# A spectral convolution whose last stage moves x and the output in half tiles

## What was changed

The inverse stage loads and stores 16 columns of w at a time, the data of one step, in place of 32: 128 rows of 4 KB. The ring of four slots becomes eight half slots in the same addresses, each with its own pair of semaphores. The order stays: a store, the wait for the store before it, and the load of what is seven half tiles ahead. TensorE waits for a load at each step in place of at every second.

```diff
-SLOTS_3 = 4
+SLOTS_3 = 8
+HALF = TILE // 2
...
-            for j in range(SLOTS_3):
-                load(0, j, SLOTS_3)
+            def half_tile(t, b, d):
+
+                j = d // 2
+                hh, w0 = j % 2, j // 2 * TILE_W + d % 2 * (TILE_W // 2)
+                return t[bass.ds(b, 1), hh * P:(hh + 1) * P, w0:w0 + TILE_W // 2, :].rearrange("b h w c -> h (b w c)")
+
+            def half_slot(d):
+                return ring[:, d % SLOTS_3 * HALF:(d % SLOTS_3 + 1) * HALF]
+
+            def load_half(b, d):
+                sp.dma_start(half_slot(d), half_tile(x, b, d)).then_inc(x_in[d % SLOTS_3], 16)
+
+            for d in range(SLOTS_3):
+                load_half(0, d)
 
             def inverse(b, first, last):
-                for j in range(TILES):
-                    sp.wait_ge(added, b * UNITS + 4 * (j + 1))
-                    sp.dma_start(x_tile(out, b, j), slot(j % SLOTS_3)).then_inc(stored[j % SLOTS_3], 16)
-                    if (first and j == 0) or (last and j + SLOTS_3 - 1 >= TILES):
+                for d in range(STEPS):
+                    sp.wait_ge(added, b * UNITS + 2 * (d + 1))
+                    sp.dma_start(half_tile(out, b, d), half_slot(d)).then_inc(stored[d % SLOTS_3], 16)
+                    if (first and d == 0) or (last and d + SLOTS_3 - 1 >= STEPS):
                         continue
-                    before = (j - 1) % SLOTS_3
-                    n = TILES // SLOTS_3 * b + (j - 1) // SLOTS_3 + 1
-                    sp.wait_ge(stored[before], 16 * n)
-                    j2 = j + SLOTS_3 - 1
-                    load(b if j2 < TILES else b + 1, j2 % TILES, SLOTS_3)
+                    n = STEPS // SLOTS_3 * b + (d - 1) // SLOTS_3 + 1
+                    sp.wait_ge(stored[(d - 1) % SLOTS_3], 16 * n)
+                    d2 = d + SLOTS_3 - 1
+                    load_half(b if d2 < STEPS else b + 1, d2 % STEPS)
...
             def turn_x(Q, s, half):
 
-                j = s // 2
-                if s % 2 == 0 and half == 0:
-                    pe.wait_ge(x_in[j], 16 * (Q + 2 * NB + 1))
+                if half == 0:
+                    pe.wait_ge(x_in[s], 16 * (Q + 2 * NB + 1))
                 wait(pe, xt_in, 2 * (8 * Q + s) + half - 1)
-                base = j * TILE + s % 2 * 2 * UNIT
+                base = s * HALF
...
             def add_x(b, u):
-                j = u // 4
-                at = j % SLOTS_3 * TILE + u // 2 % 2 * 2 * UNIT + u % 2 * C
+                at = u // 2 % SLOTS_3 * HALF + u % 2 * C
```

More of the change, by code:

```diff
@@ L119, in spectral_conv @@
         even_image = ring[:, SLOTS * TILE:].bitcast(BF16)
-        bst_both = ring[0:BROWS, SLOTS_3 * TILE:].bitcast(BF16)
+        bst_both = ring[0:BROWS, SLOTS_3 * HALF:].bitcast(BF16)
         bst = [bst_both[:, W * C:], bst_both[:, 0:W * C]]
@@ L317, in _ @@
             for s in range(SLOTS_3):
-                sp.wait_ge(stored[s], 16 * TILES // SLOTS_3 * NB)
+                sp.wait_ge(stored[s], 16 * STEPS // SLOTS_3 * NB)
         @block.gpsimd
```

## The program it belongs to

```python
fft = jnp.fft.rfftn(points, axes=(1, 2))
modes = fft[:, idx1, :20, :]                       # 20 x 20 modes
modes = jnp.einsum('xyij,bxyj->bxyi', kernel, modes)
spec = spec.at[:, idx1, :20, :].set(modes)
ifft = jnp.fft.irfftn(spec, s=(H, W), axes=(1, 2))
return ifft + points @ w_lin.T + points
```

## Where the time went without the edit

| | before |
|---|---|
| median of 3 runs | 2479.93 us (2479.63 to 2483.06) |
| profiled execution, its own time | 2488.79 us |
| span of that profile | 2487.0 us |
| TensorE matmuls (PE) busy | 2121.1 us, 85% of the span |
| VectorE (DVE) busy | 1505.9 us, 61% |
| ScalarE (ACT) busy | 1434.0 us, 58% |
| DMA over the span | 820.53 MB, mean 330 GB/s |

### Its profile

One profiled execution on the slowest core, in us unless ns is written; L12 is line 12 of the kernel. 1 busy time (PEld: TensorE's weight loads), 2 busy tenths in 40 slices (PEclk: granted clock), 3 DMA queues, 4 the chain that ended last, 5 costly groups with the idle time before them and its releaser, 6 DMA issues.

```text
span 2487.0 us, 112483 instructions
## 1 busy us (share of the span) xinstructions
PE 2121.1 (85%) x47589; PEld 1552.8 (62%) x47589; DVE 1505.9 (61%) x2311; ACT 1434.0 (58%) x2501; POOL 575.6 (23%) x525
## 2 busy tenths in 40 slices
PE   5666767677665589999999999999999999999988
PEld 1332323233454277777778777777787787787766
DVE  0000000000277878888888888888888888888844
ACT  2232323233487667766767666676676676777733
POOL 0000000000100533333333333333333333333300
PEclk8998889888888599999999999999999999999989
DMA  9999999999642169999999999999999999999978
GB/s 394 420 420 421 420 420 420 421 420 421 213 97 54 68 233 338 343 329 341 335 331 340 336 331 342 329 346 327 334 341 334 330 345 329 343 340 340 345 276 330
DMA packets 163746, 820.53 MB, mean 330 GB/s; under 512 B 64787, under 2 KB 65293, under 8 KB 65293
## 3 DMA queue, kind: packets, MB, share of 16 engines
q1 hardware_dynamic: 163164, 818.76, 88.0%
q0 software_dynamic: 432, 0.21, 0.1%
HBM read 550.69 MB, written 268.44 MB: 329 GB/s over the span
## 4 chain that ended last, share of the span: by engine, by line
PE 55%; DMA 28%; issue 6%; DVE 6%; ACT 4%; SPq 1%; ACTq 0%; DVEq 0%; POOL 0%; POOLq 0%
DMA ring<-in_x 28%; PE bank L561 16%; PE bank L523 15%; PE bank L551 7%; PE bank L532 6%; PE bank L386 6%; DVE ring L907 2%; PE bank L419 2%; PE bank L402 2%; DVE brest L892 1%; DVE ring L897 1%; ACT ring L229 1%; SPq L249 1%; SPq L304 1%; ACT spec L216 1%
## 5 line engine op out<-in xcount | busy, mean ns | idle before, releaser
L342 POOL COPY copies<-spec 124x504 bf16 (+1 forms) x512 | 563.8, 1101 | 1139.9 <-PE bank L532 987.5
L907 DVE TENSOR_TENSOR ring<-bank,ring 128x512 f32<-128x512 f32 x1024 | 659.7, 686 | 269.3 <-PE bank L561 268.1
L719 ACT COPY xt<-bank 128x512 f32<-128x512 f32 x1024 | 607.8, 594 | 291.3 <-PE bank L523 255.0
L523 PE MATMUL bank<-ident,ring 128*128 128x128 f32 x4096 | 646.3, 280 | 48.9 <-DMA ring<-in_x 33.9
L561 PE MATMUL bank<-w_two,xt 64*64 64x64 f32 x32768 | 597.9, 221 | 5.8 <-issue 5.6
L561 PEld LDWEIGHTS bank<-w_two,xt 64*64 64x64 f32 x32768 | 526.7, 135 | 117.5 <-issue 117.5
L523 PEld LDWEIGHTS bank<-ident,ring 128*128 128x128 f32 x4096 | 473.5, 141 | 142.8 <-issue 55.9
L386 PE MATMUL bank<-ring,dft_h 128*32 128x512 f32 x2048 | 300.2, 721 | 195.7 <-DMA ring<-in_x 162.0
L729 ACT CAST b<-brest 126x512 bf16<-126x512 f32 x512 | 317.0, 619 | 240.0 <-DVE brest L892 240.0
L198 DVE COPY spec<-bank 128x336 f32<-128x336 f32 x64 | 47.7, 745 | 607.6 <-PE bank L402 602.6
L892 DVE SCALAR_TENSOR_TENSOR brest<-b,part,bank 126x512 f32<-126x512 bf16 x512 | 380.3, 743 | 39.5 <-ACT b L724 35.8
(11 more groups left out here) (46 smaller groups left out, 642.7 us busy)
## 6 DMA issues: line engine op xcount, KB each, us to landing
ring<-in_x SPq DMA_DIRECT2D x512, 1024.0 KB, 9.1
out_y<-ring SPq DMA_DIRECT2D x256, 1024.0 KB, 4.8
ring<-in_k_re SPq DMA_DIRECT2D x20, 320.0 KB, 3.8
ring<-in_k_im SPq DMA_DIRECT2D x20, 320.0 KB, 4.7
dft_w<-in_t_w SPq DMA_DIRECT2D x1, 160.0 KB
inv_w<-in_t_iw POOLq DMA_DIRECT2D x1, 124.0 KB, 8.2
ident<-in_t_id SPq DMA_DIRECT2D x1, 64.0 KB
inv_h<-in_t_ih POOLq DMA_DIRECT2D x1, 63.0 KB, 10.6
```

Source lines behind the costliest of these rows:

```text
L342: pool.tensor_copy(dst, src).then_inc(copies_in, 1)
L523: last = pe.transpose(bank[half][:, P * q:P * (q + 1)], ring[:, at:at + P], ident[:])
L719: act.copy(xt[:, d % 2, half * UNIT:(half + 1) * UNIT], bank[half][:]).then_inc(xt_in, 1)
L907: dve.tensor_tensor(x_unit, sub(bank[2 + u % 4][:], 0, [[1, UW], [UW, C]]), x_unit, ALU.add).then_inc(added, 1)
```

## On the chip

Change in run time: +1.4%.

| | before | after |
|---|---|---|
| median | 2481.49 us (2479.63 to 2485.67, 4 runs) | 2516.31 us (2511.09 to 2520.05, 4 runs) |
| ratio | | 1.0136 (95% interval 1.0113 to 1.016) |
| span of the profile | 2487.0 us | 2513.4 us |

A forecast was written before the change was run, and what follows sets the result against it. TensorE was taken to set the pace, waiting almost only for loads of x; 18 us from the steady part, 7 from the tail and 1 from the last store made 26 us, giving 2454 us, range 2440 to 2481.

The forecast's parts named there:

- the wait for the store one back may hold up a load by a microsecond, which the slack covers: Inverse-stage loads: waiting for the last store may outlast one step and delay a load by a microsecond, within its slack.
- 336 GB/s at a DMA share of 0.93 leaves room to 361 GB/s: DMA in the inverse stage: the remaining limit, with room to some 361 GB/s, 5.8 us per tile.
- TensorE's 22 us of waits for x ahead of the tail turn nearly whole into time: Steady part: TensorE's 22 us of waits for loads of x should go nearly whole, say 18 us gained.
- The 6.07 us per tile: Steady part: the time TensorE needs per tile without waits, against 6.25 us per tile with them.
- The gains expected in the tail (7 us) and from the last store (1 us): After the width matmuls, 7 of 14 us of load waits may go; the last store, half as long, gives 1 us.
- The strongest way to the other side: DMA: twice as many packets, 4 KB for 8, make a tile 6.4 us and the time about 2508 us; slower: 0.13.

The follow-up runs named there:

- the cut by columns: The kernel before with every inverse-stage load and store of a whole tile issued as two transfers of 16 columns, 4 KB packets: 2541.46 us, ratio 1.025.

## Looking back

### Why the prediction was wrong

**Main cause.** The kernel became 1.4% slower because each load waits for the store issued just before the last one, and SyncE, which works in order, cannot issue the following store until that has landed. Before, the same line waited for a store issued a whole tile, about 6.2 us, earlier, which had landed after 4.8 us. After, it is issued one step, about 3.1 us, earlier and takes 5.7 us to land. So two steps could not be shorter than the time from a store to the load that its landing releases, and from there to the next store: 5.92 + 0.56 = 6.48 us on average, against the 6.25 us that two steps take where no load waits so. With 16 images of 32 steps that is 256 pairs, times 0.23 us: 59 us beyond the 2462 us that the half tiles take when the wait is for the store two back, near the measured 54. With loads five half tiles ahead the wait alone, moved to the store two back, took the time from 2536.8 to 2462.6 us. With loads six ahead the same wait cost less, 2484.0 against 2462.0 us: two steps took 6.29 us there in the traced execution, as a store's landing released its load after 5.71 us. Why an odd lead has the longer landings stays open.

**That the wait for the store one back may hold up a load by a microsecond, which the slack covers: this step failed.** The prediction saw the wait and asked only what it does to the one load. The next store stands behind the same wait in SyncE's order and has no slack, so the delay is not covered but comes again with every second store; TensorE's waits for loads grew from 31.5 to 47.0 us. The second miss in this step is a size: the landing was taken as the 4.8 us of a whole tile at most, and it was 5.7 us. By an estimate from these rows both were needed: with a landing of 4.8 us the same two steps could have taken some 5.5 us, below the 6.25 us, and the wait would have cost nothing.

In the changed kernel a store goes out about 0.5 us behind a load; with the wait for the store two back it is the load that goes out 0.5 us behind a store, and stores landed in 4.1 us. The run with the wait for the store one back and loads five ahead has both kinds: its stores issued within 0.7 us of a load landed in 5.8 us (median of 301 between 1100 and 2300 us), those issued later in 4.8 us (66). So the order on the queue goes with the long landing, but no run changed it alone.

The Trainium skill, "DMA: Bandwidth & Descriptors", section "Anatomy of one DMA", has about 2 us of fixed cost per transfer, most of it the receipt of the write, and warns that it can be long when the target is HBM (stated for transfers issued by GpSimd). The trace agrees in size: the first three half-tile stores after the change landed in 2.7 to 3.9 us, and 512 KB at the 421 GB/s of the forward stage would take some 1.25 us (an estimate). Halving a transfer halves only the smaller part.

**That 336 GB/s at a DMA share of 0.93 leaves room to 361 GB/s: wrong as a bound.** With the wait for the store two back and 4 KB packets the DMA moved 389 GB/s in the tail. And the changed kernel showed a share of 0.99 at 325 GB/s with the same packets. The share counts the time that packets took, and it rose while less was moved; what lengthened that time no run shows.

**That TensorE's 22 us of waits for x ahead of the tail turn nearly whole into time: wrong even without the chain.** With the wait for the store two back, TensorE waited for no load from 1000 us on, and yet it issued 24,874 matmuls between 1100 and 2100 us, against 24,933 before: no gain. The 6.07 us per tile that the prediction called TensorE without waits was its busy time alone. An undisturbed step takes 2.99 us in both traces. What makes 3.13 us of it is a longer step in every eight, where TensorE's loop starts over, and a still longer one in every image of 32. Before, these took 3.4 and 3.9 us on average, and the load waits stood at other steps. With the wait for the store two back those other steps fell to some 3.0 us, but the two longer kinds grew to 3.6 and 5.0 us, which took the saving back. The step of an image, in the timeline of that run:

```profile
1572.50 0.59 ACT L730 COPY xt<-bank 128x512 f32<-128x512 f32 x1 [4.16 <-PE bank L572]
1572.87 0.75 DVE L908 SCALAR_TENSOR_TENSOR ring<-b,part,brest 126x512 bf16<-126x512 bf16 x1 [3.50 <-issue]
...
1573.14 0.65 PE L534 MATMUL bank<-ident,ring 128*128 128x128 f32 x4 [1.56 <-ACT xt L730]
```

ScalarE and VectorE stand still for some 4 us, VectorE on "issue", that is, on nothing that the trace shows, and TensorE waits for ScalarE's copy. ScalarE has one such pause per image, ten between 1100 and 2100 us, 3.1 us each before and 4.0 us in that run (first before, then that run):

```profile
ACT xt L719 <- issue: 30.9, 10, 3.2
```

```profile
ACT xt L730 <- PE bank L572: 26.4, 7, 4.2
ACT xt L730 <- issue: 13.5, 3, 4.6
```

Why the pauses come, and why they grew with half tiles, was not tried.

**The gains expected in the tail (7 us) and from the last store (1 us): reached without the chain.** From the last width matmul to VectorE's last addition it took 109.2 us before (2372.6 to 2481.8) and 101.7 us with the wait for the store two back and loads six ahead (2358.5 to 2460.2): a gain of 7.5 us. With loads five ahead it took 95.9 us, a gain of 13.3 us. From the start of the last addition to the end of the span 5.2 us became 3.9 us. The changed kernel has the last store's gain, but its tail took 110.2 us (2399.3 to 2509.5), since the chain holds there too.

**The strongest way to the other side named the wrong thing.** The prediction's rival put 2508 us on the cost of twice as many packets, of 4 KB for 8, near the 2516 measured. The same packets with the wait for the store two back took 2462 us. A near time was no evidence for its reason.

### What to carry to other kernels

When transfers are made smaller, look at every wait in the issuing engine's order and count in microseconds how long before it the awaited transfer was issued; a ring cut in halves halves that lead, while a landing need not shrink with it (here it went from 4.8 to 5.7 us, and to 4.1 us at best). What stands behind the wait on that engine counts, not only what the wait guards: give up one slot of depth and wait for an older transfer (here 2516 to 2462 us). A DMA share near 1 does not show a full DMA (here 0.99 at 325 GB/s, and 1.01 at 389 GB/s); look at whether the queue that issues waits for data or for landings.

### What the runs showed of the hardware that was not expected

- Half-megabyte transfers, loads and stores mixed, came near whole ones: 389 GB/s in the tail with the wait for the store two back, 92% of the 421 GB/s of the forward stage's 1 MB loads. The Trainium skill, "DMA: Bandwidth & Descriptors", section "Measured", advises 1 MiB or more for 75% of peak (for loads issued by GpSimd). With several half-size transfers in flight, the measurement here was above that.
- Transfers cut into 64 rows of 8 KB were slow: 232 GB/s and 8.5 us to land for a half-megabyte load, against 322 GB/s and 6.0 us for 128 rows of 4 KB issued in the same order.
- Where each load waits for the store one back, it came some 0.2 us later after that store with loads an odd number of half tiles ahead than with an even number (medians of 5.89 us seven and 5.87 us five ahead, against 5.71 us six ahead). With the wait for the store two back, five and six ahead both took some 2462 us. What in the pairing does it stays open.
- The width transforms ahead of the inverse stage took 58 us in the trace of before and in that of the cut by columns (813.3 to 871.8 us before), and 50 us in the other seven (809.3 to 859.2 us after), with the same instructions. The two executions with 58 us ran 7.3 and 5.6 us over the median of their kernel, so it may belong to these executions and not to the kernels; the cause is open. It moves the start of the stage, not its pace.
